# A gated layer with its statistics, its second product and its last key moved, and a key projection issued ahead of two transpositions

### Which function is being tuned?

```python
    def _L0_xattn_ref(x, w1, v1, w2):                       # w1 = v1 = w2 = ctx_1024
        h1 = jnp.einsum('eth,efh->etf', x, w1)
        h2 = jnp.einsum('eth,efh->etf', x, v1)
        g = jax.nn.gelu(h1, approximate=False) * h2
        return jnp.einsum('etf,efh->eth', g, w2)
    ...
    def _L1_xattn_ref(q, k, v, attn_mask, key_padding_mask, Wq, Wk, Wv, Wo):
        ...
        kh = (k @ Wk.T).reshape(B, Tk, H, hd).transpose(0, 2, 1, 3)
        ...
        kh = apply_rope(kh, sin_k, cos_k)
        scores = jnp.einsum('bhqd,bhkd->bhqk', qh, kh) / np.sqrt(hd)
        scores = scores + attn_mask
        scores = jnp.where(key_padding_mask[:, None, None, :], NEG_INF, scores)
        attn = jax.nn.softmax(scores, axis=-1)
        out = jnp.einsum('bhqk,bhkd->bhqd', attn, vh)
        ...
    x = x + _L0_xattn_ref(_layernorm(x, axis=-1), ctx_1024, ctx_1024, ctx_1024)
    ...
    x = x + _L1_xattn_ref(_layernorm(x, axis=-1), ctx_1024, ctx_1024, mask_1x1xSxS2_fk0, mask_BxS2_bk0, ...)
```

### What was edited?

In the gated layer the keys are cut into two chunks of 128 and a last single key. The last key's row of each batch is transposed once for all batches and put into the transposed context by GpSimd; its part of y is a multiply-add on VectorE, from a copy of it that each context load brings. Statistics of x are taken tile by tile, four tiles ahead. y and the residual of tile t run in the step of tile t+1. The order of the first loads differs. In cross attention the key projection of unit u+1 is issued right behind the scores of unit u, ahead of the first two pairs of transpositions instead of between them.

```diff
-def stage_ctx_glu(nc, k, x, ident, ctxN, ahead):
-    JZ = NJ * JC
+def stage_ctx_glu(nc, k, x, ident, ctxN, ctx_last, ahead):
+    NC, LAST = 2, J - 1
+    JF = NC * P
...
-        cN = [sb(f"ctx_N{i}", [JR, BT, NJ, D]) for i in range(WAYS)]
-        cT = [sb(f"ctx_T{i}", [P, BT, JZ]) for i in range(2)]
+        cN = [sb(f"ctx_N{i}", [P, BT * NC + 1, D]) for i in range(WAYS)]
+        cT = [sb(f"ctx_T{i}", [P, BT, J]) for i in range(2)]
+        lN, lT = sb("last_N", [P, D]), sb("last_T", [P, P])
...
+        x_stats, x_mv = [sb(f"x_stats{i}", [P, 6]) for i in range(WAYS)], [sb(f"x_mean_var{i}", [P, 2]) for i in range(WAYS)]
+        x_var, x_rstd = [sb(f"x_var{i}", [P, 1]) for i in range(WAYS)], [sb(f"x_rstd{i}", [P, 1]) for i in range(WAYS)]
...
-                sp.dma_start(cN[slot][:, :, :, :], ctxN[t]).then_inc(landed[slot], 16)
+                sp.dma_start(cN[slot][:, :, :], ctxN[t]).then_inc(landed[slot], 16)
             sp.dma_start(k.ident[:, :], ident).then_inc(ident_landed, 16)
+            sp.dma_start(lN[:, :], ctx_last).then_inc(lasts_landed, 16)
             x_rows = x.rearrange("(t b) s h -> (b s) t h", b=BT)
-            for t, (lo, hi) in enumerate(GROUPS):
-                sp.dma_start(k.X[:, lo:hi, :], x_rows[:, lo:hi, :]).then_inc(x_landed[t], 16)
-                load(t, t)
+
+            def load_x(g):
+                lo, hi = GROUPS[g]
+                sp.dma_start(k.X[:, lo:hi, :], x_rows[:, lo:hi, :]).then_inc(x_landed[g], 16)
+            load_x(0)
+            load(0, 0)
+            load_x(1)
+            load(1, 1)
+            load(2, 2)
+            load(3, 3)
+            load_x(2)
+            load_x(3)
...
                 for w in range(WAYS):
                     sp.wait_ge(y_ready, WAYS * i + w + 1)
+                    sp.wait_ge(last_added, WAYS * i + w + 1)
                     load(WAYS * i + w + WAYS, w)
             for dst, src in ahead:
...
-            for t in range(WAYS):
-                body(t, t)
-            with eng.Fori(0, NT // WAYS - 2) as i:
+            for t in range(2 * WAYS):
+                body(t, t % WAYS)
+            with eng.Fori(0, NT // WAYS - 3) as i:
                 for w in range(WAYS):
-                    body(WAYS * i + WAYS + w, w)
+                    body(WAYS * i + 2 * WAYS + w, w)
             for w in range(WAYS):
...
-                for c in range(NJ):
-                    m = pe.transpose(pC[b][:, c * JC:(c + 1) * JC], cN[slot][0:JC, b, c, :], k.ident[0:JC, 0:JC])
+                for c in range(NC):
+                    m = pe.transpose(pC[b][:, c * P:(c + 1) * P], cN[slot][:, b * NC + c, :], k.ident[:, :])
                 m.then_inc(c_turned, 1)
...
+                pe.wait_ge(last_put, t + 1)
...
-                for c in range(NJ):
+                for c in range(NC):
                     for b in range(BT):
                         o = c * P + b * S
                         m = pe.matmul(pY[b * S:(b + 1) * S, 0:D], gT[slot % 2][:, o:o + S],
-                                      cN[slot][0:JC, b, c, :], start=(c == 0), stop=(c == NJ - 1))
+                                      cN[slot][:, b * NC + c, :], start=(c == 0), stop=(c == NC - 1))
...
+                    pe.wait_ge(lasts_landed, 16)
+                    pe.transpose(pG[:, 0:P], lN[:, :], k.ident[:, :]).then_inc(lasts_turned, 1)
...
                 if nxt:
                     for b in range(BT):
                         ctx_transpose(*nxt, b)
+                if not (isinstance(t, int) and t == 0):
+                    y(t - 1, (slot - 1) % WAYS)
                 g_transpose(t, slot)
                 if nxt:
                     h(*nxt)
                 if second:
                     transpose(*second)
-                y(t, slot)
             tiles(pe, body)
+            y(NT - 1, (NT - 1) % WAYS)
...
+                    act.wait_ge(lasts_turned, 1)
+                    act.activation(lT[:, :], pG[:, 0:P], ACT.Copy).then_inc(lasts_copied, 1)
...
-            def look_at(g):
-                lo, hi = GROUPS[g]
-                dve.wait_ge(x_landed[g], 16)
-                for t in range(lo, hi):
-                    dve.bn_stats(k.BNS[:, t, :], k.X[:, t, :]).then_inc(stats, 1)
-                dve.wait_ge(stats, hi)
-                for t in range(lo, hi):
-                    dve.bn_aggr(k.MV[:, t, :], k.BNS[:, t, :]).then_inc(means, 1)
+            def look(t, slot):
+                dve.bn_stats(x_stats[slot][:, :], k.X[:, t, :]).then_inc(stats, 1)
+
+            def moments(t, slot):
+                dve.wait_ge(stats, t + 1)
+                dve.sem_inc(dve_waited, 1)
+                dve.bn_aggr(x_mv[slot][:, :], x_stats[slot][:, :]).then_inc(means, 1)
 
             def norm(t, slot):
-                if isinstance(t, int) and t in (0, 4):
-                    dve.wait_ge(rstd_done, 1 if t == 0 else len(GROUPS))
+                dve.wait_ge(rstd_done, t + 1)
...
-                dve.tensor_tensor(gh[slot % 2][:, :], ge[slot % 2][:, :], pH[:, 0:JZ], ALU.mult).then_inc(gh_ready, 1)
+                dve.tensor_tensor(gh[slot % 2][:, :], ge[slot % 2][:, :], pH[:, 0:J], ALU.mult).then_inc(gh_ready, 1)
+
+            def add_last(t, slot):
+                dve.wait_ge(gh_ready, t + 1)
+                dve.scalar_tensor_tensor(out=k.X[:, t, :], in0=cN[slot][:, BT * NC, :], scalar=gh[slot % 2][:, LAST:J],
+                                         in1=k.X[:, t, :], op0=ALU.mult, op1=ALU.add).then_inc(last_added, 1)
 
             def add(t, slot):
                 dve.wait_ge(y_ready, t + 1)
+                dve.wait_ge(last_added, t + 1)
                 residual_tile(dve, k, t, pY[:, 0:D], added, 2 * t)
...
-                nxt, second = after(t, slot, 1), after(t, slot, 2)
+                nxt, second, fourth = after(t, slot, 1), after(t, slot, 2), after(t, slot, FIRST)
                 if isinstance(t, int) and t == 0:
                     norm(t, slot)
                     norm(*nxt)
                     ctx_copy(t, slot, 1)
                     ctx_copy(t, slot, 3)
-                    look_at(1)
                     gate(t, slot)
-                if isinstance(t, int) and 1 <= t < 3:
-                    look_at(t + 1)
+                    add_last(t, slot)
+                    dve.wait_ge(x_landed[1], 16)
+                if isinstance(t, int) and t == 2 * WAYS - 1:
+                    dve.wait_ge(x_landed[2], 16)
+                    dve.wait_ge(x_landed[3], 16)
                 if nxt:
                     ctx_copy(*nxt, 1)
                     ctx_copy(*nxt, 3)
                 if second:
                     norm(*second)
+                if fourth:
+                    look(*fourth)
+                if not (isinstance(t, int) and t == 0):
+                    add(t - 1, (slot - 1) % WAYS)
+                if fourth:
+                    moments(*fourth)
                 if nxt:
                     gate(*nxt)
-                if isinstance(t, int) and t == NT - 1:
-                    aggregate(dve, k, added, 2 * t, 0, t)
-                add(t, slot)
+                    add_last(*nxt)
...
+            aggregate(dve, k, added, 2 * NT - 2, 0, NT - 1)
+            add(NT - 1, (NT - 1) % WAYS)
...
-            for g, (lo, hi) in enumerate(GROUPS):
-                pool.wait_ge(means, hi)
-                pool.tensor_scalar(k.SD[:, lo:hi], k.MV[:, lo:hi, 1], 1.0, EPS, ALU.mult, ALU.add).then_inc(var_eps, 1)
-                pool.wait_ge(var_eps, g + 1)
-                pool.tensor_tensor(k.RSTD[:, lo:hi], k.SD[:, lo:hi], half_neg[:, lo:hi], ALU.pow).then_inc(rstd_done, 1)
+
+            def deviation(t, slot):
+                pool.wait_ge(means, t + 1)
+                pool.sem_inc(pool_waited, 1)
+                pool.tensor_scalar(x_var[slot][:, :], x_mv[slot][:, 1:2], 1.0, EPS, ALU.mult, ALU.add).then_inc(var_eps, 1)
+                pool.wait_ge(var_eps, t + 1)
+                pool.tensor_tensor(x_rstd[slot][:, :], x_var[slot][:, :], half_neg[:, 0:1], ALU.pow).then_inc(rstd_done, 1)
+
+            def put_last(t, slot):
+                wait(pool, h_ready, t - 1)
+                pool.tensor_copy(cT[slot % 2][:, :, LAST], lT[:, ts(t, BT)]).then_inc(last_put, 1)
+
+            def body(t, slot):
+                nxt, fourth = after(t, slot, 1), after(t, slot, FIRST)
+                if isinstance(t, int) and t == 0:
+                    for n in range(FIRST):
+                        deviation(n, n)
+                    pool.wait_ge(lasts_copied, 1)
+                    put_last(t, slot)
+                if nxt:
+                    put_last(*nxt)
+                if fourth:
+                    deviation(*fourth)
+            tiles(pool, body)
...
                     scores(t, slot, j)
+                    if not end:
+                        kk(*nxt, u + 1)
                     if some:
                         if j == 1:
                             wait(pe, o_scaled, u - 2)
                         else:
```

(77 more changed lines are left out.)

### Where does the old version spend its time?

The page is one execution under the profiler, slowest core; times in us unless marked ns, Lnnn a source line. Parts: engine busy times, 40 slices in busy tenths (PEclk is TensorE's granted clock), DMA queues, the critical chain, the costliest instruction groups (busy, mean ns, idle before and its releaser), DMA issues. The chain is left out here.

```text
span 2308.4 us, 80861 instructions
## 1 busy us (share of the span) xinstructions
PE 2092.6 (91%) x27756; PEld 1545.3 (67%) x27757; DVE 1553.7 (67%) x5587; ACT 1276.3 (55%) x3619; POOL 1075.2 (47%) x1063
## 2 busy tenths in 40 slices
PE   7989999997999899979999999999799999877992
PEld 4657777774667677756777777777466666645991
DVE  4578888884777743348998889898566676632441
ACT  3555555555888433336777777777455555411330
POOL 1024444343888300007777777775466666440124
PEclk9999999997999899998999999999899999888996
DMA  6640000000000000000111111111400000000112
GB/s 153 173 138 1 0 0 0 0 1 1 1 0 0 1 1 0 0 26 25 36 42 38 34 34 36 44 34 44 170 1 0 0 0 0 1 30 15 47 40 70
DMA packets 41351, 71.52 MB, mean 31 GB/s; under 512 B 6320, under 2 KB 30768, under 8 KB 40624
## 3 DMA queue, kind: packets, MB, share of 16 engines
q1 hardware_dynamic: 37936, 63.56, 9.3%
q0 software_dynamic: 3328, 6.82, 0.9%
HBM read 60.93 MB, written 9.44 MB: 30 GB/s over the span
## 5 line engine op out<-in xcount | busy, mean ns | idle before, releaser
L2273 ACT ACTIVATE xat_scores<-xat_scores,xat_least 128x257 f32<-128x257 f32 x512 | 258.5, 505 | 83.9 <-DVE xat_least L2414 83.6
L2414 DVE CUSTOM_DVE_ANT_0 xat_scores<-bank,xat_mask_b 128x257 f32<-128x257 f32 x512 | 202.7, 419 | 51.3 <-PE bank L2119 45.2
L1050 POOL TENSOR_TENSOR gqa_rnorm<-gqa_norm_min,gqa_minus_half 128x12 f32<-128x12 f32 x64 | 145.8, 2278 | 104.7 <-DVE gqa_norm_min L1127 104.7
L2175 PE MATMUL bank<-ident,xat_scores 128*128 128x128 f32 x1024 | 189.6, 288 | 0.2 <-DVE xat_p_T L2421 0.2
L2175 PEld LDWEIGHTS bank<-ident,xat_scores 128*128 128x128 f32 x1024 | 116.0, 141 | 81.9 <-issue 43.8
L690 POOL TENSOR_TENSOR lin_q_softmax<-lin_q_exp,lin_q_rsum 128x512 f32<-128x512 f32 x64 | 66.7, 1042 | 222.5 <-DVE lin_q_rsum L751 222.5
L1693 DVE SCALAR_TENSOR_TENSOR X<-bank,expert_shares,X 128x128 f32 (+1 forms) x256 | 72.0, 344 | 130.9 <-PE bank L1607 130.7
L1630 ACT ACTIVATE moe_gelu<-bank 128x512 f32<-128x512 f32 x128 | 76.4, 597 | 146.1 <-PE bank L1597 146.1
L1368 POOL TENSOR_TENSOR bat_scores<-bat_scores,bat_max 128x512 f32<-128x512 f32 x128 | 130.4, 1040 | 32.5 <-DVE bat_max L1400 32.5
L1607 PEld LDWEIGHTS bank<-moe_w,moe_gelu 128*128 128x128 f32 x1024 | 124.2, 192 | 30.8 <-issue 18.2
L1400 DVE CUSTOM_DVE_ANT_0 bat_scores<-bank,bat_causal_add 128x128 f32<-128x128 f32 x512 | 110.7, 286 | 47.2 <-PE bank L1256 47.2
(11 more groups left out here) (320 smaller groups left out, 5929.2 us busy)
## 6 DMA issues: line engine op xcount, KB each, us to landing
glu_ctx_N<-in_ctxN SPq DMA_DIRECT2D x32, 576.0 KB, 4.3
xat_ctx_T<-in_ctxT SPq DMA_DIRECT2D x32, 516.0 KB, 3.6
xat_pad<-in_xat_pad SPq DMA_DIRECT2D x32, 128.5 KB, 3.3
expert_w<-in_glx_w SPq DMA_DIRECT2D x1, 4096.0 KB, 14.7
slot_rows<-gqa_zero_rows SPq DMA_DIRECT2D x1, 2560.0 KB, 11.2
slt_rows<-slot_rows SPq DMA_DIRECT2D x40, 64.0 KB
slot_results<-slt_y POOLq DMA_DIRECT2D x40, 64.0 KB, 1.8
moe_w<-in_moe_w SPq DMA_DIRECT2D x2, 1024.0 KB
```

Of the source, the lines that this page charges most:

```text
L1050: pool.tensor_tensor(rn[h][:, :], sm[h][:, :], half_neg[:, :], ALU.pow).then_inc(rnorm, 1)
L2175: m = pe.transpose(dst[:, c * P:(c + 1) * P], sx[j % 2][:, g, c * P:(c + 1) * P], k.ident[:, :])
L2273: act.activation(sx[j % 2][:, g, :], sx[j % 2][:, g, :], ACT.Exp, bias=mn[j % 2][g][:, 0:1], scale=-1.0, accum_out=sm[j % 2][:, g:g + 1]). ...
L2414: dve.tensor_tensor_reduce(sx[j % 2][:, g, :], pS[g][:, 0:J], mb[slot][:, j, :], 1.0, BIG, ALU.add, ALU.min, mn[j % 2][g][:, 0:1]).then_in ...
```

### How fast was the old version?

| what | value |
|---|---|
| time, median of 3 runs | 2310.03 us (2305.34 to 2310.92) |
| profiled execution, its own time | 2310.89 us |
| its span | 2308.4 us |
| TensorE busy in the span | 2092.6 us, 91% |
| VectorE, ScalarE, GpSimd busy | 1553.7, 1276.3, 1075.2 us |
| gated layer, about 0 to 140 us: TensorE, VectorE, ScalarE, GpSimd busy | 113.47, 75.21, 62.86, 7.74 us |
| cross attention, 1044 to 1619 us: the same four | 562.34, 513.65, 448.92, 402.24 us |
| one load of a context tile in the gated layer | 576.0 KB, 4.3 us from issue to landing (median) |
| VectorE in the gated layer, mean of one: context copy, norm, statistics, residual, gate | 417, 339, 294, 284, 424 ns |

### What was predicted before the run?

VectorE's steps were to bound the steady gated layer, blocks of statistics and slow TensorE its start; in cross attention VectorE was busiest beside TensorE. 2310 - 9 - 7.5 - 2 = 2291.5 us; likeliest 2292 us, range 2282 to 2304.

### Faster or slower?

New time over old: 1.0051, so slower.

| | before | after |
|---|---|---|
| time, median | 2308.72 us (2304.03 to 2312.84, 10 runs) | 2320.23 us (2317.17 to 2322.52, 10 runs) |
| ratio, 95% interval | | 1.0051 (1.0041 to 1.0061): slower by 0.5% |
| span of the profiled execution | 2308.4 us | 2317.7 us |
| gated layer: start to first normalised tile of the next layer | 139.9 us | 111.0 us |
| linear attention to experts | 890.7 us | 890.9 us |

The gated layer gave 28.9 us and cross attention took 41.1 us. Its 3.1 us are no part of the explanation.

A forecast was written before the change was run, and what follows sets the result against it.

The forecast's parts named there:

- The gated layer's steady part: Gated layer after the first seven tiles: VectorE's steps sum to 2.9 us, some 2.95 us a tile for 3.30; 25 tiles save 9 us.
- Its start: Gated layer's first seven tiles: without the blocks of statistics they run nearer 4.3 us a tile, saving 7 to 8 us.
- an earlier speed-up of TensorE: Gated layer's start: TensorE, waiting less, may speed up earlier; up to 6 us more, 2 us counted in the sum.
- The swap in cross attention: Key projection brought forward for nothing; ScalarE's first copy 0.25 us later, mostly into its waits: about 0, 3 us gained to 4 lost.
- The prediction's own way to slower: Cross attention: delayed copy holds TensorE's next transpositions 0.2 us in 128 units, 26 us against 18 gained, 2318 us; slower 0.05.
- Loads asked for later: Gated layer: loads are asked for later, but two tiles are about 5 us and one lands in 4.3 us.

### Why was the prediction wrong?

The forecast was 2292 us (2282 to 2304); 2320 us was measured. One step failed, and a second was mis-sized in the other direction.

**The gated layer's steady part: right.** The forecast was 2.95 us a tile in place of 3.30, for VectorE's sum of steps, 9 us in all. From the h matmuls of the seventh tile (28.8 us) on the layer ended 28.9 - 18.3 = 10.6 us earlier.

**Its start: right in kind, too small.** Taking the statistics in the gate's wait instead of in blocks, with TensorE slow at first, was to give 7.5 us, and an earlier speed-up of TensorE 2 us more, 6 at most. The seventh h starts at 28.8 us and was at 47.0 us: 18.3 us in place of 9.5. Which of the two terms was too small no run separates. The speed-up is the likelier one: before, twelve transpositions took 1.98 us until 44.5 us and 1.11 us from 49.1 us; now eight take 1.97 us at 11.6 us and 1.04 us at 15.4 us, so the start has two slow tiles and not seven. The gated layer alone made the kernel 2279.9 us, 0.9873 of before.

**The swap in cross attention: this is the step that failed, and the main cause of the result.** It was put at "about 0, between 3 us gained and 4 lost", since VectorE does not wait for the projection and ScalarE's first copy would be late by 0.25 us, "mostly into its waits". The swap alone, put into the kernel before, made it 2348.9 us, 1.0166 of before, and cross attention 638.8 in place of 597.5 us, 0.32 us for each of 128 units. That ScalarE itself would take the delay in its waits was right (its wait for the first pair grew from 31.2 to 84.3 us between 1100 and 1580 us). Two things were wrong in the step:

- The first pair comes 0.54 us later, and ScalarE's copy of it 0.48 us, and not 0.25. Distances of starts on TensorE give it: scores to first pair 1.08 us before and 1.62 us after, of which the projection's own place takes 0.54 us (1303.70 to 1304.24), against 0.43 us between the pairs (1313.39 to 1313.82). TensorE's weight load stands idle for 0.33 us between the scores, which use the array in parts of 32 rows, and the first full-height weights behind them, whichever instruction comes first (the first row is from the kernel before, the second from the changed one):

```profile
1313.11 0.20 PEld L2175 LDWEIGHTS bank<-ident,xat_scores 128*128 128x128 f32 x2 [0.33 <-issue]
...
1303.70 0.30 PEld L2189 LDWEIGHTS bank<-xat_ctx_kept,xat_w_k 128*128 128x128 f32 x2 [0.33 <-issue]
```

  The Trainium skill's page "TensorEngine Tiling (Array Packing)", Key Properties, says that a change of tiling mode drains the engine. The 0.33 us agree with that, and that gap has to be paid in both orders.

- It was asked what ScalarE waits for, and not who waits for ScalarE. The first pair's PSUM bank is the one that the output product is written to. Rows of a typical unit, before (L2119 scores, L2286 ScalarE's copy, L2137 output) and after (L2180, L2346, L2198):

```profile
1307.26 0.72 PE L2119 MATMUL bank<-xat_k_cos,xat_q_blocks 32*128 32x257 f32 x8
...
1308.81 0.38 ACT L2286 ACTIVATE xat_p_T<-bank 128x256 f32<-128x256 f32 x1 [0.61 <-PE bank L2175]
...
1309.48 0.27 PE L2137 MATMUL bank<-ident,xat_p_rsum_wide 128*128 128x128 f32 x1
```

```profile
1312.04 0.72 PE L2180 MATMUL bank<-xat_k_cos,xat_q_blocks 32*128 32x257 f32 x8
...
1314.08 0.38 ACT L2346 ACTIVATE xat_p_T<-bank 128x256 f32<-128x256 f32 x1 [0.62 <-PE bank L2236]
...
1314.51 0.14 PEld L2198 LDWEIGHTS bank<-ident,xat_p_rsum_wide 128*128 128x128 f32 x1 [0.27 <-ACT xat_p_T L2346]
1314.51 0.33 PE L2198 MATMUL bank<-ident,xat_p_rsum_wide 128*128 128x128 f32 x1
```

  Before, the copy ended 0.29 us ahead of the output (1309.19 against 1309.48). After, where the output waits for it, 0.05 us are left between them (1314.46 against 1314.51), so the slack was about 0.24 us. The swap made the copy 0.48 us later, and the output came 0.25 us later, 2.47 us behind the scores in place of 2.22; in one unit of four it comes later still, up to 2.75 us behind them. TensorE waited for the copy once in each unit (32.9 us in 100 units), and VectorE's mixing of the output waited in turn (27.9 us). From there the delay reached the last minimum, the next scores and so the next unit: in three units of four the mixing starts 0.30 to 0.39 us later behind the scores than before, and the unit is longer by the same amount. Cutting that copy from 0.38 to 0.17 us, with the swap kept, took cross attention from 638.6 to 613.4 us; with the old order the same cut gave 1.1 us. That shows the copy as the cause of 25 of the 41 us.

The losing order is not a matter of the two pairs standing back to back: with the projection behind the second pair cross attention took 606.5 us, with no wait for the copy. Nor is it the gated layer's new timing, as cross attention took 597.7 us behind it with the old order. The remaining 17 us of the swap are not isolated by a run. With the short copy the output still started 0.10 us later than with the old order on average (2.33 against 2.23 us behind the scores), since the short copy still ended 0.27 us later than the full one had and TensorE came 0.04 us later to the end of the third pair; by an estimate from these starts that is some 12 us in 128 units. Another candidate that was only argued is the second pair's copy on ScalarE, which comes behind an exponential and was late as well.

The prediction's own way to slower was close to the mechanism: the delayed copy holding back TensorE's next transpositions by 0.2 us a unit, 26 us, against a gain of 18. It had been given a chance of 0.05. The copy did hold TensorE back, but at the output matmuls and not at the transpositions (0.5 us of waits for it there in the whole kernel), and it came to 41 us against 29. No list of waits before the change shows this wait: a wait that is not there yet shows only as a small slack.

**Loads asked for later: right.** A load lands 3.8 us after its issue (4.3 before), and TensorE waited for one only once, 0.2 us, between 50 and 100 us.

### What carries over to other kernels?

- Before an instruction is moved ahead of another, measure the slack of everyone who waits for the one that is pushed back: its end, its copy's end, and the start of the next user of that bank. Here it was 0.24 us against a delay of 0.48 us. What the moved instruction itself waits for says nothing of this.
- The key projection's old place had little slack on either side: one pair earlier cost 41 us, most of it through the bank, one pair later cost 9 us and two pairs later 38 us through the key rotation. In this loop TensorE was busy 98% of the time and VectorE 89%, and of the four orders that were run the old one, which looks arbitrary, was the fastest. A neighbouring order is tried by itself.
- Two independent edits in one change are measured apart: here -30 us and +39 us were hidden in +11.5 us. The gated layer alone, at 2279.9 us, is the kernel to keep.

### What did the runs show of the hardware?

TensorE's two speeds. The granted-clock column of the profile reads 1.00 in every stretch of the first 50 us of both kernels, yet the same transpositions take 1.98 us in one part and 1.11 us in another. By the column this is the higher level, 2.4 GHz; by the durations, about twice as long, it would be the lower, 1.2 GHz. Durations of one form of instruction have to be read to see it. Before the change the rise comes between the transpositions at 44.5 and 49.1 us, and TensorE was busy for 19.1 of the 20 us from 30 to 50 us (windows of the kernel before; columns are busy us of TensorE, its weight loads, VectorE, ScalarE, GpSimd, then granted clock):

```profile
30.00:40.00 10.00, 9.14 (x88) 5.66 (x81) 3.37 (x10) 2.72 (x8) 1.21 (x1) 1.00 0.23 61
40.00:50.00 10.00, 10.00 (x105) 6.64 (x103) 4.20 (x13) 4.00 (x12) 0.00 (x0) 1.00 0.44 119
```

In the changed kernel the rise comes between the transpositions at 11.6 and 15.4 us, and TensorE was busy for 2.99 of the first 10 us and for 9.19 of the next 10. What brings the rise, and why it comes so much earlier, is open. It matters here: 18 of the gated layer's 29 us were gained in the part in which TensorE was at its slower pace before.
